# Tridiagonalisation with columns carried at a free scale

**Profile.** How to read it: one execution, slowest core, us unless ns; L and a number is a source line. 1 busy time by engine, 2 the same in 40 slices (tenths; PEclk the granted TensorE clock), 3 DMA queues, 4 the chain that set the end, 5 groups by cost and what they waited for, 6 DMA issues and landing times.

```text
span 649.9 us, 11386 instructions; the slowest of 8 cores (648.5 to 649.9 us)
## 1 busy us (share of the span) xinstructions
PE 438.5 (67%) x2454; PEld 340.9 (52%) x2454; DVE 546.3 (84%) x3565; ACT 298.5 (46%) x942; POOL 213.9 (33%) x712
## 2 busy tenths in 40 slices
PE   1888888877776655544257673670036999999993
PEld 1766666655554433322257563550024788888871
DVE  2888888888888888888898998999973789999982
ACT  0344443444444444444467571221002677778873
POOL 6343444333333333333324330001001134444443
PEclk9999999999999999999996585555556999999997
DMA  6900000000000000000000000000000001001112
GB/s 100 213 3 1 2 1 2 1 2 1 2 1 2 2 1 2 1 2 1 2 1 2 1 2 0 2 1 1 0 1 1 0 2 30 25 25 30 31 46 62
DMA packets 7108, 9.74 MB, mean 15 GB/s; under 512 B 2317, under 2 KB 2949, under 8 KB 7039
## 3 DMA queue, kind: packets, MB, share of 16 engines
q1 hardware_dynamic: 7039, 9.01, 5.9%
HBM read 5.07 MB, written 3.93 MB: 14 GB/s over the span
## 4 chain that ended last, share of the span: by engine, by line
DVE 46%; PE 28%; ACT 10%; POOL 8%; issue 8%; POOLq 0%; DVEq 0%; ACTq 0%
PE bank L1184 10%; DVE inv_pivots L549 7%; DVE Qt L553 5%; DVE refl L381 4%; PE bank L1189 4%; PE bank L1190 3%; PE bank L1191 3%; ACT reflect_cols L1035 3%; POOL A L944 3%; DVE reflect_cols L437 3%; ACT reflect_cols L1028 2%; ACT urow_outer L1017 2%; DVE u_norm L381 2%; DVE piv L634 2%; PE bank L1225 2%
## 5 line engine op out<-in xcount | busy, mean ns | idle before, releaser
L1028 ACT ACTIVATE reflect_cols<-reflect_cols 119x1 f32<-119x1 f32 (+58 forms) x118 | 23.9, 203 | 126.5 <-DVE reflect_cols L437 126.5
L1035 ACT ACTIVATE reflect_cols<-reflect_cols,deltaI 118x1 f32<-118x1 f32 (+58 forms) x118 | 45.6, 386 | 56.3 <-DVE reflect_cols L458 56.3
L1184 PE MATMUL bank<-refl,hident 119*119 119x1 f32 (+58 forms) x236 | 42.7, 249 | 35.0 <-POOL refl L948 35.0
L549 DVE RECIPROCAL inv_pivots<-Qt 120x14 f32<-120x14 f32 x354 | 60.7, 213 | 0.3
L944 POOL TENSOR_TENSOR A<-A,urow_outer 118x118 f32<-118x118 f32 (+58 forms) x118 | 36.0, 305 | 66.1 <-ACT urow_outer L1017 66.1
L1184 PE MATMUL bank<-refl,reflect_cols 119*119 119x2 f32 (+58 forms) x236 | 42.9, 250 | 21.9 <-DVE reflect_cols L452 20.1
L1184 PEld LDWEIGHTS bank<-refl,hident 119*119 119x119 f32 (+58 forms) x236 | 32.6, 193 | 45.2 <-POOL refl L948 45.1
L941 POOL TENSOR_TENSOR mcol<-reflect_cols 118x1 f32<-118x1 f32 (+58 forms) x118 | 21.8, 185 | 104.9 <-DVE reflect_cols L480 102.6
L1184 PEld LDWEIGHTS bank<-refl,reflect_cols 119*119 119x119 f32 (+58 forms) x236 | 32.6, 193 | 42.9 <-DVE reflect_cols L452 42.8
L1184 PE MATMUL bank<-refl 119*119 119x5 f32 (+58 forms) x236 | 43.1, 253 | 15.9 <-DVE refl L381 14.7
L1184 PEld LDWEIGHTS bank<-refl 119*119 119x119 f32 (+58 forms) x236 | 32.6, 193 | 34.3 <-DVE refl L381 32.7
(11 more groups left out here) (418 smaller groups left out, 1455.5 us busy)
## 6 DMA issues: line engine op xcount, KB each, us to landing
x_all<-in_x_dram SPq DMA_DIRECT2D x4, 960.0 KB, 16.9
out_dram<-o SPq DMA_DIRECT2D x16, 240.0 KB, 2.5
w_s<-in_L_gnn_W_dram SPq DMA_DIRECT2D x2, 256.0 KB
b_s<-in_L_gnn_b_dram SPq DMA_DIRECT2D x1, 240.0 KB
wo_s<-in_L_gnn_wo_w_dram SPq DMA_DIRECT2D x1, 60.0 KB
gwb<-in_L_gnn_g_w_dram SPq DMA_DIRECT2D x1, 60.0 KB
phb<-in_L_gnn_ph_w_dram SPq DMA_DIRECT2D x1, 60.0 KB
thb<-in_L_gnn_th_w_dram SPq DMA_DIRECT2D x1, 60.0 KB
```

Of the source, the lines that this page charges most:

```text
L549: step(dve.reciprocal(inv_pivots[:, s, :], Qt[:, i - 1, s, :]))
L1028: act.activation(reflect_cols[0:n, INV_ROOT:INV_ROOT + 1], reflect_cols[0:n, INV_S:INV_S + 1], ACT.Sqrt).then_inc(root_ready, 1)
L1035: act.activation(reflect_cols[0:r, P1:P1 + 1], reflect_cols[0:r, V_COL:V_COL + 1], ACT.Identity, scale=reflect_cols[0:r, INV_NORM:INV_NORM ...
L1184: return te.matmul(dst, lhsT, rhs, start=True, stop=True)
```

**Starting point.**

| what | us |
|---|---|
| median of 3 runs | 651.93 |
| the profiled execution, its time | 651.63 |
| its span on the slowest core | 649.9 |
| TensorE busy | 438.5 (67%) |
| VectorE busy | 546.3 (84%) |
| ScalarE busy | 298.5 (46%) |
| GpSimd busy | 213.9 (33%) |
| VectorE busy in 120 to 180 | 52.27 of 60 |
| ScalarE busy in 120 to 180 | 25.43 of 60 |
| GpSimd busy in 120 to 180 | 23.63 of 60 |

**Task.**

```python
degv = A.sum(axis=0) + A.sum(axis=1) - jnp.diagonal(A)
dinv = degv ** (-0.5)
Ln = dinv[:, None] * (jnp.diag(degv) - A) * dinv[None, :]
_, U = jnp.linalg.eigh(Ln)
agg = jnp.einsum('vn,bvd->bnd', U, features)
h = relu(agg @ W1 + b1); out = h @ W2 + b2
...                                        # attention over the 512 columns, then U again
return jnp.einsum('nv,bvd->bnd', U, z) + z
```

**Change tried.** The next column is formed at another scale. The product vector is multiplied by the reciprocal root as soon as it is made; ScalarE negates it and adds the guard before the reflector's scales are known (`V_GUARDED`), and the last instruction multiplies only by a `SHARE` and adds. The true scale of each column (`INV_NORM * ROOT`) is kept in `scale_back`, is used to form `D_COL` and `U_BESIDE`, and multiplies the off-diagonal elements after the last reflection. The correction of the product vector takes four terms in place of three (`refl` has 9 planes in place of 7, the dot products 6 columns in place of 5), `mcol` is formed from `GAP_COL` and `D_COL`, and the diagonal element comes by a transpose of `A_COLUMN` in place of a product with `hident`. Left out below: the names, the new buffers and semaphores, and a memset of `scale_back` to 1.

```diff
-                dots, pairs, s_ = bank[1][0:n, 0:3], bank[1][0:n, 3:5], bank[1][0:n, 1:2]
-                zcol, proj, half_diagonal = bank[0][0:n, 0:1], bank[2][0:n, 0:2], bank[3][0:r, 0:1]
-                (sign, inv_s, signed_half_s, inv_root, root, dcol, inv_u1, inv_norm, p1, uv_s, vcol, half_gap, gap_part,
+                r = n - 1
+                dots, pairs, s_ = bank[1][0:n, 0:4], bank[1][0:n, 4:6], bank[1][0:n, 2:3]
+                zcol, proj, old_diagonal = bank[0][0:n, 0:1], bank[2][0:n, 0:2], bank[3][0:r, n - 1:n]
+                (sign, inv_s, signed_half_s, inv_root, root, inv_u1, inv_norm, vcol, guard, share, gap_,
                  change) = (reflect_cols[0:n, i:i + 1] for i in range(CHANGE + 1))
                 pre, am = pair_scratch[0:n, :], refl[0:r, COLUMN_A, n - 1:n]
 
...
                 signed = here()
                 if k:
                     dve.wait_ge(dve_steps, mark['second', k - 1])
-                step(ttr(scratch[0:n, 0:3], refl[0:n, M2:U_HAT + 1, n - 1], dots, change))
+                    dve.wait_ge(beside_ready, k)
+                step(ttr(scratch[0:n, 0:4], refl[0:n, GAP_COL:U_HAT + 1, n - 1], dots, change))
                 changed = here()
                 dve.wait_ge(dve_steps, signed)
                 step(dve.tensor_tensor(signed_half_s, s_, sign, op=ALU.mult))
...
 
                 dve.wait_ge(root_ready, k + 1)
                 step(dve.reciprocal(root, inv_root))
+                dve.wait_ge(dve_steps, scaled)
+                step(stt(pre, inv_root.broadcast_to([n, 2]), signed_half_s, pairs, ALU.mult, ALU.add))
+                half_sum = here()
                 dve.wait_ge(z_done, k + 1)
                 dve.wait_ge(dve_steps, changed)
-                dve.tensor_tensor(vcol, change, zcol, op=ALU.add).then_inc(v_ready, 1)
-                dve.wait_ge(dve_steps, scaled)
-                step(stt(pre, inv_root.broadcast_to([n, 2]), signed_half_s, pairs, ALU.mult, ALU.add))
-                dve.wait_ge(dve_steps, here())
+                stt(vcol, zcol, change, inv_root, ALU.add, ALU.mult).then_inc(v_ready, 1)
+                dve.wait_ge(dve_steps, half_sum)
                 step(stt(u1_norm[0:n, k, :], root.broadcast_to([n, 2]), sign, pre, ALU.mult, ALU.add))
                 dve.wait_ge(dve_steps, here())
                 dve.reciprocal(reflect_cols[0:n, INV_U1:INV_NORM + 1], u1_norm[0:n, k, :]).then_inc(inv_u1_ready, 1)
 
+                dve.wait_ge(inv_u1_ready, k + 1)
+                dve.tensor_tensor(refl[0:r, U_HAT:U_AGAIN + 1, r - 1], am.broadcast_to([r, 2]), inv_u1[0:r].broadcast_to([r, 2]),
+                                  op=ALU.mult).then_inc(u_ready, 1)
                 dve.wait_ge(proj_done, k + 1)
+                step(stt(share, inv_norm, proj[:, 0:1], proj[:, 1:2], ALU.mult, ALU.add))
+                shared = here()
                 dve.wait_ge(inv_s_ready, k + 1)
-                step(dve.tensor_tensor(Db[0:n, k + 1:k + 2], proj[:, 0:1], inv_s, op=ALU.mult))
+                step(stt(Db[0:n, k + 1:k + 2], inv_s, proj[:, 0:1], root, ALU.mult, ALU.mult))
                 measured = here()
-                dve.wait_ge(inv_u1_ready, k + 1)
-                dve.tensor_tensor(refl[0:r, U_BESIDE:U_HAT + 1, r - 1], am.broadcast_to([r, 2]), inv_u1[0:r].broadcast_to([r, 2]),
-                                  op=ALU.mult).then_inc(u_ready, 1)
+                dve.wait_ge(guarded, k + 1)
+                dve.wait_ge(u_ready, k + 1)
+                dve.wait_ge(dve_steps, shared)
+                stt(refl[0:r, COLUMN_A, r - 1:r], refl[0:r, U_HAT, r - 1:r], share[0:r], guard[0:r], ALU.mult, ALU.add).then_inc(a_ready, 1)
+                dve.tensor_tensor(scale_back[0:n, k + 1:k + 2], inv_norm, root, op=ALU.mult).then_inc(scale_ready, 1)
+
+                dve.wait_ge(old_diagonal_done, k + 1)
                 dve.wait_ge(dve_steps, measured)
-                step(stt(uv_s, inv_norm, proj[:, 1:2], Db[0:n, k + 1:k + 2], ALU.mult, ALU.add))
-                dve.wait_ge(p1_ready, k + 1)
-                dve.wait_ge(u_ready, k + 1)
-                dve.wait_ge(dve_steps, here())
-                stt(refl[0:r, COLUMN_A, r - 1:r], refl[0:r, U_HAT, r - 1:r], uv_s[0:r], p1[0:r], ALU.mult, ALU.subtract).then_inc(a_ready, 1)
-
-                dve.wait_ge(old_diagonal_done, k + 1)
-                step(stt(half_gap[0:r], Db[0:r, k + 1:k + 2], 0.5, half_diagonal, ALU.mult, ALU.add))
+                step(dve.tensor_scalar(gap_[0:r], Db[0:r, k + 1:k + 2], old_diagonal, -1.0, ALU.add, ALU.mult))
                 halved = here()
                 dve.wait_ge(a_ready, k + 2)
-                step(dve.tensor_tensor(dcol[0:r], refl[0:r, COLUMN_A, r - 1:r], refl[0:r, A_COLUMN, r - 1:r], op=ALU.add))
+                dve.wait_ge(scale_ready, k + 1)
+                step(stt(refl[0:r, D_COL, r - 1:r], refl[0:r, COLUMN_A, r - 1:r], scale_back[0:r, k + 1:k + 2],
+                         refl[0:r, A_COLUMN, r - 1:r], ALU.mult, ALU.add))
                 dve.wait_ge(dve_steps, halved)
-                step(dve.tensor_tensor(gap_part[0:r], refl[0:r, U_HAT, r - 1:r], half_gap[0:r], op=ALU.mult))
-                mark['parts', k] = here()
-                dve.wait_ge(dve_steps, here())
-                step(stt(refl[0:r, M2, r - 1:r], gap_part[0:r], -2.0, dcol[0:r], ALU.mult, ALU.add))
+                step(dve.tensor_tensor(refl[0:r, GAP_COL, r - 1:r], refl[0:r, U_HAT, r - 1:r], gap_[0:r], op=ALU.mult))
                 mark['second', k] = here()
 
             for k in range(STEPS):
...
 
             step(dve.tensor_copy(V[:, :], refl[:, U_HAT, 0:STEPS][:, ::-1]))
             mark['reflectors'] = here()
-            step(dve.tensor_scalar(u1_norm[0:1, STEPS, 1:2], refl[0:1, COLUMN_A, 0:1], -1.0, None, ALU.mult))
+            link(dve.tensor_scalar(u1_norm[0:1, STEPS, 1:2], refl[0:1, COLUMN_A, 0:1], -1.0, None, ALU.mult))
+            step(dve.tensor_tensor(u1_norm[0:1, 0:STEPS + 1, 1], u1_norm[0:1, 0:STEPS + 1, 1], scale_back[0:1, :], op=ALU.mult))
             dve.wait_ge(A_ready, STEPS + 1)
             step(dve.tensor_copy(Db[0:1, N - 1:N], A[0:1, 0:1]))
...
                 if k:
-                    pool.wait_ge(dve_steps, mark['parts', k - 1])
-                    pool.tensor_tensor(out=mcol[0:n, :], in0=reflect_cols[0:n, GAP_PART:GAP_PART + 1],
-                                       in1=reflect_cols[0:n, DCOL:DCOL + 1], op=ALU.subtract).then_inc(nm_ready, 1)
+                    pool.wait_ge(dve_steps, mark['second', k - 1])
+                    pool.tensor_scalar(mcol[0:n, :], refl[0:n, GAP_COL, n - 1:n], -0.5, refl[0:n, D_COL, n - 1:n],
+                                       ALU.mult, ALU.subtract).then_inc(nm_ready, 1)
...
                 act.wait_ge(v_ready, k + 1)
-                act.wait_ge(inv_u1_ready, k + 1)
-                act.activation(reflect_cols[0:r, P1:P1 + 1], reflect_cols[0:r, V_COL:V_COL + 1], ACT.Identity,
-                               scale=reflect_cols[0:r, INV_NORM:INV_NORM + 1], bias=deltaI[0:r, r - 1:r]).then_inc(p1_ready, 1)
+                act.activation(reflect_cols[0:r, V_GUARDED:V_GUARDED + 1], reflect_cols[0:r, V_COL:V_COL + 1], ACT.Identity,
+                               scale=-1.0, bias=deltaI[0:r, r - 1:r]).then_inc(guarded, 1)
+                act.wait_ge(u_ready, k + 1)
+                act.wait_ge(scale_ready, k + 1)
+                act.activation(refl[0:r, U_BESIDE, r - 1:r], refl[0:r, U_HAT, r - 1:r], ACT.Copy,
+                               scale=scale_back[0:r, k + 1:k + 2]).then_inc(beside_ready, 1)
...
-                mm(bank[1][0:n, 0:5], refl[0:n, COLUMN_A, n - 1:n].broadcast_to([n, n]), refl[0:n, U_HAT:ZERO + 1, n - 1]).then_inc(dots_done, 1)
+                mm(bank[1][0:n, 0:6], refl[0:n, COLUMN_A, n - 1:n].broadcast_to([n, n]), refl[0:n, U_HAT:ZERO + 1, n - 1]).then_inc(dots_done, 1)
...
-                mm(bank[3][0:n, 0:1], hident[0:n, n - 1:n].broadcast_to([n, n]), refl[0:n, A_COLUMN, n - 2:n - 1]).then_inc(old_diagonal_done, 1)
+                te.transpose(bank[3][0:n, 0:n], refl[0:n, A_COLUMN, n - 2:n - 1].broadcast_to([n, n]), ident[0:n, 0:n]).then_inc(old_diagonal_done, 1)
```

More of the change, by code:

```diff
@@ L56, in spectral_attention_mix @@
      FIRST_SIGN, FIRST_HEAVIER, HEAVIER_SIGN, SIGN, COLUMNS) = range(23)
-    (HALF_SIGN, INV_S, SIGNED_HALF_S, INV_ROOT, ROOT, DCOL, INV_U1, INV_NORM, P1, UV_S, V_COL, HALF_GAP, GAP_PART,
-     CHANGE) = range(14)
-    M2, U_BESIDE, U_HAT, COLUMN_A, A_COLUMN, UNIT, ZERO = range(7)
+    (HALF_SIGN, INV_S, SIGNED_HALF_S, INV_ROOT, ROOT, INV_U1, INV_NORM, V_COL, V_GUARDED, SHARE, GAP, CHANGE) = range(12)
+    GAP_COL, D_COL, U_BESIDE, U_HAT, U_AGAIN, COLUMN_A, A_COLUMN, UNIT, ZERO = range(9)
     ctx = ExitStack()
@@ L150, in spectral_attention_mix @@
         mrow_outer = sb("mrow_outer", [N, N])
-        refl = sb("refl", [N, 7, N])
+        refl = sb("refl", [N, 9, N])
+        scale_back = sb("scale_back", [N, STEPS + 1])
         reflect_cols = sb("reflect_cols", [N, CHANGE + 1])
```

(15 more changed lines are left out.)

**Predicted.** The column's chain from one COLUMN_A to the next was taken to bind, early also the matrix update; 4.6 (38 early), 5.4 (30 middle) and 13 us (50 late) make 23, less 3 for waits and end instructions: 632 us, range 621 to 644.

**Outcome.** Faster: a run takes 0.99% less time than it did.

The changed kernel takes 645.29 us (645.03 to 646.16, 4 runs) against 651.97 us: 0.9901 of the time, with a 95% interval of 0.9887 to 0.9914. That is 6.7 us faster where 20 were forecast; the time lies above the range.

The account below looks back on a forecast made before the run.

Parts of the forecast that it names:

- ScalarE's part of the next column: ScalarE's 0.39 us (P1) between reciprocal and COLUMN_A: forecast to hang on the product vector alone and lie beside the chain.
- The half sum: In the column's chain: moved ahead of the product vector, it starts at 153.62 instead of 153.70, saving 0.08 us a step.
- the way to a slower end: Matrix update binds in nearly all steps, mcol starts 0.05 us later in each of 118: about 658 us; slower had chance 0.06.
- the 50 steps forecast as late: Last 50 of the 118 reflections, priced at the column chain's full saving of 0.26 us each, 13 us.
- From the reciprocal to the next column: Reciprocal's end to COLUMN_A: reflector 0.03, share 0.08 behind it and 0.21 long, handover 0.03; 0.35 for 0.53 us, 0.18 saved.
- The small instructions added lie beside the chain: scale_back, U_BESIDE and a fourth term were taken to lie beside the column's chain.
- the forecast 0.26: Column chain's saving a step: 0.18 us behind the reciprocal plus 0.08 from the half sum's earlier slot.
- The product vector comes some 0.15 us later: In the column's chain: the delay was priced at nothing because the projection was waiting anyway.
- The early steps: First 38 steps, where the matrix update binds as well: only the diagonal's transpose, 0.41 for 0.53 us, saves 0.12 each, 4.6 us.

**Why the prediction was wrong.**

The forecast was 632 us, in a range of 621 to 644; measured were 645.3, a gain of 6.7 us for a forecast 20. The direction was right, the size three times too large.

**What was right.** ScalarE's part of the next column left the chain: in the last 28 steps the column used to start 0.03 us after it, and now it ends 0.34 us before the column starts. The half sum, moved ahead of the product vector, brought what was priced: from the reciprocal of the root to the start of the second reciprocal the last 28 steps take 0.56 us in place of 0.65, and 0.08 were forecast. Above 90 wide it is 0.58 in place of 0.74, and 0.10 of that is a gain that the prediction did not name: the product ahead of the reciprocal no longer lasts until a pass of GpSimd over the matrix ends (0.21 us in place of 0.31).

**The main cause.** Over the first 90 reflections the loop that updates the matrix had 0.2 to 0.3 us of slack a step (the diagonal element lay ready for 0.30 us at widths from 59 to 30, and the first outer product started 0.30 us after its vector at widths above 90, behind the root). The change made this loop longer: GpSimd's vector mcol takes 0.284 us in place of 0.185, because it is formed by another kind of instruction, and from gap to GAP_COL it is 0.27 us in place of 0.19. With the column a little faster, the two met and the matrix update now sets the period, with no wait left above the handover. With mcol shortened by that 0.10 us alone (its constant factor left out) the changed kernel took 640.2 us, 5.1 less; with the same longer mcol alone the kernel before took 654.4 us, only 2.5 more than without it. The prediction named this loop, as binding in the first 38 steps and as the way to a slower end, but it took mcol at its old length and counted only a start 0.05 us later; from the start of gap to that of mcol it became 0.10 us longer (it put two more products ahead of mcol, where the program has one instruction more, scale_back). Of the 13.3 us that are missing from the forecast, these 5.1 are the part that a run gave back. The next largest part is the handover below: 0.10 us in each of the 50 steps forecast as late would be 5 us, which is an estimate, and no run gave it back.

**From the reciprocal to the next column, forecast at 0.35 us from the end of the one to the start of the other in place of 0.53.** This is the term that failed where nothing else binds. In the last 28 steps, start to start, it went from 0.67 to 0.61 us, where 0.51 were forecast. The handover from the share (the factor that VectorE makes out of a projection) to the column was taken as 0.03 us, and it is 0.13 us or more in every kernel run. Moving the diagonal product from between them did not shorten it, nor did taking the share's scalar operand out of PSUM. The traces show why: the column's wait for the share is not on its own instruction but on a separate one ahead of it, which starts 0.04 us after the share, lasts 0.05, and is followed by the column 0.04 us later. The 0.03 us hold for ScalarE's part, which the column's instruction waits for itself and which came last before the change. The 0.13 us stood in the profile of before: in the steps above 90 wide both inputs of the column, ScalarE's and VectorE's, were there, and it started 0.13 us later.

**"The small instructions added lie beside the chain".** They do not quite: VectorE takes them in order between the column and the reciprocal of the next dots. In the last 28 steps that reciprocal starts 0.12 us after the dots are there, against 0.09 before; in an ordinary step this is 0.02 us more. Together with the handover (0.10) and a stretch that was shorter before than the one read at 68 wide (0.03) this turns the forecast 0.26 into 0.11 us, and by 0.11 us the middle value of the 28 steps did fall. The mean fell by only 0.08: the changed kernel has four long steps among the 28, the kernel before two. In each of the four one instruction of VectorE starts 0.3 to 0.4 us late although nothing that it waits for is missing, and from one to the next it is 128 VectorE instructions, wait instructions counted; between the two of the kernel before it is 128 as well. The prediction had no term for such steps.

**"The product vector comes some 0.15 us later, but the projection was waiting, so I price that at nothing".** It does come 0.17 us later (with the matrix 68 wide it ends 0.40 us after the start of the root's reciprocal, in place of 0.23). In the first 60 steps the share starts 0.04 us after the projection's end, so the projection, begun later, is what it waits for; above 90 wide that holds it 0.16 us beyond the point at which the reflector would have let it go.

**The early steps, forecast at 0.12 us for the cheaper diagonal, since the matrix update "binds as well".** It did not bind there before: with mcol made 0.10 us longer in the kernel before and nothing else changed, a step above 90 wide took only 0.02 us more. From the diagonal to gap it did become 0.10 us shorter above 90 wide. From gap to mcol it became 0.10 longer, which took that back. From the start of mcol to that of the outer product it went from 0.49 to 0.39 us, as 0.20 us of waiting behind the root went and mcol itself took 0.10 of them. With 0.03 more on GpSimd's side about 0.06 us a step were left.

**What stays open.** No run changed which wait stands on the column's own instruction, so what a short handover would give is not measured, and what holds VectorE back in the long steps is not known. In the run with the short mcol GpSimd's passes met a product of the column's chain above 60 wide (0.31 to 0.36 us in place of 0.21), so its 5.1 us are not all that the matrix loop costs. No run relieved both loops at once without lengthening VectorE's queue, so what the column's chain alone allows is not measured.

**What to carry to other kernels.**

In a loop of two chains over the same engines, price both before shortening one: take the slack of the second from the waits in the profile, and put each instruction that changes its form into the sum at the length of its new form. Read a handover from the same pair of instructions in the profile, not from the shortest one on the page, and see which of an instruction's waits stands on it and which in a wait instruction ahead of it. An instruction that is on nobody's data path still stands in its engine's queue; look at what comes behind it.

**What the runs showed of the hardware.**

- GpSimd needs 0.284 us for a difference of one element a row with a constant factor and the second operand as a per-row scalar, and 0.185 for the plain difference of two columns, as means over all widths (0.289 and 0.189 above 90 wide, 0.278 and 0.180 below 30), with either kernel around them.
- VectorE needs 0.21 us for a sum that reads one operand as a per-row scalar from PSUM, and 0.148 for the same value with that operand as a tensor and the constant as the scalar.
- COLUMN_A's product has two inputs in SBUF. GpSimd makes two passes over the matrix A in each step, to subtract the outer products. In the kernel before, none of its 118 took over 0.245 us; in the changed one 39 did, up to 0.45, and each of the 39 ended within 0.02 us of the end of a pass of GpSimd over A, as with the matrix 68 wide, where the pass starts at 152.73 and COLUMN_A at 152.74 and both last 0.32 us. The Trainium skill, page "SBUF — State Buffer", section "Who interferes with whom", has it that VectorE with two inputs in SBUF and GpSimd reading SBUF share a port, and that the second to issue waits until the first is done. The trace agrees: 109 of the 118 started inside such a pass, and all of them ended 0.01 to 0.02 us after it or, where too little of the pass was left for that to matter (under 0.2 us, 58 of them), kept their 0.21 us. The mean of all 118 went from 0.212 to 0.238 us. One, which took 0.45 us, had started 0.02 us ahead of the pass. In the kernel before, two other products of the chain with both inputs in SBUF met these passes above 90 wide: the one that writes u_norm took 0.31 us and the share 0.35, and they ended with a pass in 29 and 28 of the 29 steps.
- A TensorE product in two passes against one transpose, for the same diagonal element: these instructions themselves were busy 42.7 us and 38.9 us, but TensorE's busy time fell by 23 us over the kernel, as they overlap with their neighbours; the time from the start of the diagonal to gap fell by 0.10 us in the steps above 90 wide.
- The Trainium skill, page "Perfetto Trace Analysis", section "Identifying Dependency Chains", says that an instruction that waits on several engines may get separate wait instructions put ahead of it. The trace agrees: in both kernels one with two waits, which takes 0.050 us, stands ahead of each COLUMN_A, and in the changed kernel one with one wait, which takes 0.021 us, ahead of each gap and D_COL (both waits of D_COL are for VectorE). Behind the first a result reaches COLUMN_A in 0.13 us, behind the second it reaches gap in 0.11, and a result that the instruction waits for itself reaches it in 0.03 to 0.04 us.
